# A turned mask set by a GpSimd select, router logits from extra product columns, and an order by ranks

### What is the reference?

```python
scores = einsum('bhqd,bhkd->bhqk', qh, kh) * scale            # first attention, 16 heads of 16
scores = where(mask, scores, -inf); attn = softmax(scores)    # mask: key <= query
...
attn = out * gate @ out_w                                     # second attention, not masked
x = _ln(src + attn, n1_g, n1_b)
xr = x.reshape(-1, d)
logits = xr @ moe_gate_w + moe_gate_b
top_v, top_i = top_k(logits, 2)
wts = softmax(top_v, axis=-1)
chosen = max(top_i, axis=-1)                                  # one expert per row
sel = outs of expert `chosen` (W1, layer norm, gelu, W2) 
moe = sel * sum(wts)
return _ln(x + moe, n2_g, n2_b)
...
scores = where(mask4, neg, scores); probs = softmax(scores)   # third attention, key <= query
```

### What was edited?

After it the causal mask is no longer put into X before `cross`; a new GpSimd step `later` sets the masked exponentials in pts to zero by a select over 16 heads x 128 columns, and `mix` waits for it. The router's logits are no longer computed from the transposed normalized x1: the router's weights, times the gain, are eight further columns of the products b_v and c_out (for c_out folded with w_out once, steps l_gain, l_turn, l_fold), and c_route corrects their sum by the mean and the root. `plan` ranks steps with an age for each part of the kernel and a bias for each kind of step (144 values; most are cut here). Wider tiles, waits and loads go with it.

```diff
         self.add(k("pool", "split"), 1.1, k("dve", "scores"))
         self.add(k("pe", "turn"), 0.14, k("pool", "split"), reader=k("act", "turn"))
         self.add(k("act", "turn"), 0.28, k("pe", "turn"))
-        self.add(k("pe", "cross"), 1.6 + s, k("act", "turn"), reader=k("act", "cross"))
+        self.add(k("pe", "cross"), 1.45, k("act", "turn"), reader=k("act", "cross"))
         self.add(k("act", "cross"), 2.1, k("pe", "cross"))
-        self.add(k("pe", "mix"), 1.1, k("act", "cross"), values, reader=k("act", "mix"))
+        if a != 1:
+            self.add(k("pool", "later"), 2.05, k("act", "cross"))
+        self.add(k("pe", "mix"), 1.1, k("act", "cross") if a == 1 else k("pool", "later"), values, reader=k("act", "mix"))
         self.add(k("act", "mix"), 0.6, k("pe", "mix"))
 
     def wait(self, key, *others):
@@ -143,13 +145,15 @@
     for k in range(E):
         s.add(sp("w_up", k), 0.33, sp("zero", ZEROS - 1), begin=84.0 + 4 * k)
     for k in range(E):
-        s.add(sp("w_down", k), 0.33, sp("zero", ZEROS - 1), begin=120.0 + 4 * k)
+        s.add(sp("w_down", k), 0.33, sp("zero", ZEROS - 1), dve("l_fold", 0), begin=120.0 + 4 * k)
     s.add(sp("rows", 0), 2.2, begin=24.0)
     s.add(sp("table", 0), 1.4, begin=150.0)
     s.add(dve("ids", 0), 0.9, sp("rows", 0), begin=60.0)
     s.line(0, [("pe", "w_fold", 0.9), ("dve", "w_fold", 0.45)])
     s.begin[pe("w_fold", 0)] = 14.0
     s.add(dve("z_fold", 0), 1.8, begin=18.0)
+    s.add(dve("l_gain", 0), 0.4, dve("z_fold", 0))
+    s.line(0, [("pe", "l_turn", 0.45), ("act", "l_turn", 0.6), ("pe", "l_fold", 0.8), ("dve", "l_fold", 0.7)], dve("l_gain", 0))
     for b in range(B):
         s.line(b, [("sp", "a_x", 0.33), ("dve", "a_stat", 0.95), ("pool", "a_rstd", 0.62), ("dve", "a_norm", 0.47), ("pe", "a_T", 0.23),
                    ("act", "a_T", 0.39), ("pe", "a_q", 0.95), ("dve", "a_q", 0.45)])
@@ -161,9 +165,9 @@
         s.core(b, 0, dve("a_q", b), act("a_kv", b), act("a_kv", b))
         s.line(b, [("pe", "b_o", 0.45), ("dve", "b_o", 0.65), ("pe", "b_oT", 0.23), ("act", "b_oT", 0.39), ("pe", "b_res", 0.87),
                    ("dve", "b_res", 0.45), ("dve", "b_stat", 0.95), ("pool", "b_rstd", 0.62), ("dve", "b_norm", 0.47),
-                   ("pe", "b_T", 0.23), ("act", "b_T", 0.39), ("pe", "b_v", 0.92), ("act", "b_v", 0.65)], act("mix", b, 0))
+                   ("pe", "b_T", 0.23), ("act", "b_T", 0.39), ("pe", "b_v", 0.97), ("act", "b_v", 0.85)], act("mix", b, 0))
         s.wait(dve("b_res", b), pool("a_bias", b))
-        s.wait(pe("b_v", b), dve("z_fold", 0))
+        s.wait(pe("b_v", b), dve("z_fold", 0), dve("l_gain", 0))
         s.add(pool("b_bias", b), 0.8, dve("b_norm", b), sp("rows", 0))
         s.add(sp("keep_x", b), 0.33, pool("b_bias", b))
         s.line(b, [("pe", "b_k", 0.87), ("act", "b_k", 0.8)], act("b_T", b))
@@ -171,10 +175,11 @@
         s.wait(dve("b_q", b), act("b_v", b))
         s.core(b, 1, act("b_qT", b), act("b_k", b), act("b_v", b))
         s.line(b, [("pe", "c_o", 0.45), ("dve", "c_o", 0.65), ("pe", "c_oT", 0.23), ("act", "c_oT", 0.39), ("pe", "c_gate", 0.87),
-                   ("act", "c_gate", 0.6), ("dve", "c_gate", 0.5), ("pe", "c_out", 0.87), ("dve", "c_out", 0.52), ("dve", "c_stat", 0.95),
-                   ("pool", "c_rstd", 0.62), ("dve", "c_norm", 1.1), ("pe", "c_x1T", 0.23), ("act", "c_x1T", 0.39),
-                   ("pe", "c_logits", 0.47), ("dve", "c_route", 1.3), ("pe", "c_place", 0.4), ("dve", "c_place", 0.45),
-                   ("pool", "c_scatter", 1.05)], act("mix", b, 1))
+                   ("act", "c_gate", 0.6), ("dve", "c_gate", 0.5), ("pe", "c_out", 0.87), ("dve", "c_out", 0.7), ("dve", "c_stat", 0.95),
+                   ("pool", "c_rstd", 0.62), ("dve", "c_norm", 1.1)], act("mix", b, 1))
+        s.line(b, [("dve", "c_route", 1.5), ("pe", "c_place", 0.4), ("dve", "c_place", 0.55), ("pool", "c_scatter", 1.05)], pool("c_rstd", b))
+        s.wait(pool("c_scatter", b), dve("c_norm", b))
+        s.wait(pe("c_out", b), dve("l_fold", 0))
         s.line(b, [("act", "c_sum", 0.22), ("dve", "c_sum", 0.85)], dve("c_route", b))
         s.wait(pool("c_scatter", b), dve("c_sum", b), *[sp("zero", k) for k in range(ZEROS)])
         s.wait(dve("c_sum", b), pe("c_out", b))
@@ -184,7 +189,7 @@
             s.wait(sp("a_x", b), sp("keep_x", u))
             s.wait(dve("a_norm", b), dve("c_out", u))
             s.wait(act("a_cT", b), pe("a_kv", u), sp("keep_c", u))
-            s.wait(act("a_T", b), pe("c_logits", u))
+            s.wait(act("a_T", b), dve("c_gate", u))
             s.wait(act("a_kv", b), pe("c_o", u))
             s.wait(dve("a_q", b), pool("c_scatter", u))
         if b >= CSLOTS:
@@ -265,7 +270,49 @@
...
+AGE = {"a": 4.5, "t": 3.0, "g": 8.75, "e": 5.0}
+BIAS = {
+    ("act", "a_T", None): -39.0, ("act", "a_cT", None): 5.0, ("act", "a_kv", None): -8.0, ("act", "b_T", None): 8.0, ("act", "b_k", None): -38.0,
...
+    ("pool", "later", 0): 66.0, ("pool", "later", 2): 21.0, ("pool", "split", 0): -41.0, ("pool", "split", 1): -38.0, ("pool", "split", 2): 35.0,
+    ("pool", "t_bias", None): -70.0, ("pool", "t_rstd", None): -12.0, ("pool", "t_rstd2", None): 40.0, ("sp", "a_c", None): 25.0,
...
+}
...
-    rest = {k: v - age * k[2] for k, v in rest.items()}
+    rest = {k: v - AGE[part_of(k)] * k[2] + BIAS.get((k[0], k[1], k[3]), 0.0) for k, v in rest.items()}
...
-(ORDER, NUMBER, BANK, EMPTIED, _), SPAN = plan(all_steps(), 0.1, 3.0)
+(ORDER, NUMBER, BANK, EMPTIED, _), SPAN = plan(all_steps(), 0.1)
...
-        w_vz = sb("w_vz", [P, C, D + H])
+        w_vz = sb("w_vz", [P, C, D + H + E])
         w_gate = sb("w_gate", [P, C, D])
-        w_out = sb("w_out", [P, C, D])
+        w_out = sb("w_out", [P, C, D + E])
...
+                elif name == "later":
+
+                    n = NUMBER[b, a]
+                    s.after("act", "cross", b, a)
+                    w = pts[n % 2].rearrange("p (h q) -> p h q", h=H)
+                    s.end(pool.affine_select(out=w, in_=w, compare_op=ALU.is_ge, fill=0.0, base=0, pattern=[[0, H], [1, P]], channel_multiplier=-1))
...
+                    s.after("dve", "c_norm", b)
...
-                    s.loaded(masks_turned, 16 * 12)
+                    s.loaded(masks_turned, 16 * 6)
                     causal(mask_bf)
...
-                if a != 1:
-                    causal(maskT_bf)
                 for g in range(4):
                     c, h = g // 2, g % 2
                     for r in range(4):
                         rows = slice(32 * r, 32 * r + 32)
                         pe.matmul(X[r][:, g * P:(g + 1) * P], sel[rows, g, :], maxT[n % 2][rows, :],
-                                  start=(a == 1), stop=True, skip_group_check=True)
...
-                s.after("act", "cross", b, a)
+                if a == 1:
+                    s.after("act", "cross", b, a)
+                else:
+                    s.after("pool", "later", b, a)
...
-                    s.end(project(m[:, 0:D + H], xT[u], w_vz))
+                    s.after("dve", "l_gain", 0)
+                    s.end(project(m[:, 0:D + H + E], xT[u], w_vz))
...
-                    s.end(project(m[:, 0:D], qT[u], w_out))
-                elif name == "c_x1T":
-                    s.after("dve", "c_norm", b)
-                    s.end(transposes(m, halves(x1[u][:, 0:D])))
-                elif name == "c_logits":
-                    s.after("act", "c_x1T", b)
-                    s.end(project(m[:, 0:E], oT[u], w_route))
+                    s.after("dve", "l_fold", 0)
+                    s.end(project(m[:, 0:D + E], qT[u], w_out))
+                elif name == "l_turn":
+
+                    s.loaded(weights0, W0_ALL)
+                    s.end(transposes(m, [w_out[:, c, k * P:(k + 1) * P] for k in range(C) for c in range(C)]))
+                elif name == "l_fold":
+
+
+                    s.after("act", "l_turn", 0)
+                    s.after("dve", "l_gain", 0)
+                    for c in range(C):
+                        for k in range(C):
+                            pe.matmul(m[:, c * E:(c + 1) * E], w2_all[:, (k * C + c) * P:(k * C + c + 1) * P], w_vz[:, k, D + H:], start=(k == 0), stop=(k == C - 1))
+                    for k in range(C):
+                        pe.matmul(m[:, 2 * E:3 * E], ones[:, :], w_vz[:, k, D + H:], start=(k == 0), stop=(k == C - 1))
+                    for k in range(C):
+                        ins = pe.matmul(m[:, 3 * E:4 * E], col_b[:, k:k + 1].broadcast_to([P, P]), w_route[:, k, :], start=(k == 0), stop=(k == C - 1))
+                    s.end(ins)
...
-                    s.after("pe", "c_logits", b - SLOTS)
+                    s.after("dve", "c_gate", b - SLOTS)
...
+                    act.copy(raw[u], m[:, D + H:D + H + E])
...
+                elif name == "l_turn":
+                    m = filled("l_turn", b)
+                    s.end(act.copy(w2_all[:, 0:2 * D], m))
...
+                elif name == "l_gain":
+
```

(78 more changed lines are left out.)

### Where does the old version spend its time?

The page is one execution under the profiler, slowest core; times in us unless marked ns, Lnnn a source line. Parts: engine busy times, 40 slices in busy tenths (PEclk is TensorE's granted clock), DMA queues, the critical chain, the costliest instruction groups (busy, mean ns, idle before and its releaser), DMA issues.

```text
span 684.2 us, 20065 instructions
## 1 busy us (share of the span) xinstructions
PE 618.1 (90%) x7944; PEld 471.3 (69%) x7944; DVE 444.7 (65%) x1309; ACT 370.3 (54%) x835; POOL 267.7 (39%) x646
## 2 busy tenths in 40 slices
PE   3999999999899999999978899999937899989996
PEld 3877777888778777788856566665824566766664
DVE  2636665578873555556888588666758766888543
ACT  1655545655446555565521667677762556665443
POOL 5243232222240222211231475666458855443322
PEclk9999999999999999999988999999977799999998
DMA  7998954651210200000115747454031111010000
GB/s 195 316 298 289 305 184 155 199 159 20 70 57 17 73 17 10 17 25 2 43 47 159 231 138 199 132 155 120 29 109 33 34 32 50 27 55 3 17 18 31
DMA packets 63316, 69.60 MB, mean 102 GB/s; under 512 B 10480, under 2 KB 55160, under 8 KB 63224
## 3 DMA queue, kind: packets, MB, share of 16 engines
q1 hardware_dynamic: 60728, 63.81, 30.3%
q0 software_dynamic: 1536, 4.33, 2.0%
q10 hardware_dynamic: 960, 0.20, 0.1%
HBM read 40.83 MB, written 30.47 MB: 104 GB/s over the span
## 4 chain that ended last, share of the span: by engine, by line
PE 72%; ACT 10%; DVE 5%; POOL 4%; issue 4%; DMA 4%; ACTq 1%; POOLq 0%; SPq 0%; DVEq 0%
PE ps L889 18%; PE ps L881 9%; PE ps L896 9%; PE ps L958 8%; PE ps L939 7%; PE ps L971 7%; PE ps L1093 5%; ACT pts L1157 5%; PE ps L1083 4%; PE ps L917 3%; PE ps L954 2%; ACT arenas L1226 2%; DMA x_keep<-arenas 1%; DMA arenas<-in_x 1%; DVE negmax L1304 1%
## 5 line engine op out<-in xcount | busy, mean ns | idle before, releaser
L1304 DVE TENSOR_REDUCE negmax<-ps 128x16 f32<-128x2048 f32 x48 | 109.9, 2290 | 63.9 <-PE ps L939 63.9
L1157 ACT ACTIVATE pts<-ps 128x1024 f32<-128x1024 f32 x96 | 93.1, 1022 | 69.5 <-PE ps L958 69.2
L881 PE MATMUL ps<-ident,arenas 128*128 128x128 f32 x452 | 74.7, 280 | 17.4 <-ACT arenas L1246 11.8
L881 PEld LDWEIGHTS ps<-ident,arenas 128*128 128x128 f32 x452 | 53.7, 143 | 35.6 <-ACT arenas L1246 12.2
L784 POOL TENSOR_TENSOR rstd<-mv,minus_half 128x1 f32<-128x1 f32 x64 | 37.0, 578 | 84.9 <-DVE mv L1270 84.5
L800 POOL CAST parts<-negmax 128x16 bf16<-128x16 f32 x48 | 10.2, 212 | 140.2 <-DVE negmax L1304 140.2
L1093 PE MATMUL ps<-w,arenas 128*128 x176 | 42.8, 387 | 4.0 <-ACT arenas L1226 3.5
L958 PE MATMUL ps<-arenas 32*128 32x128 f32 x960 | 44.4, 302 | 0.0
L954 PE MATMUL ps<-maxT,sel 32*128 32x128 bf16 x768 | 44.3, 218 | 0.0
L1093 PEld LDWEIGHTS ps<-w,arenas 128*128 128x128 f32 x176 | 32.0, 190 | 15.5 <-issue 11.9
L1083 PE MATMUL ps<-w,arenas 128*128 x88 | 41.3, 596 | 0.4 <-DVE arenas L1453 0.2
(11 more groups left out here) (330 smaller groups left out, 1518.6 us busy)
## 6 DMA issues: line engine op xcount, KB each, us to landing
sorted_x<-zeros SPq DMA_DIRECT2D x29, 528.0 KB, 5.9
arenas<-table SPq DMA_DIRECT2D x22, 388.5 KB, 3.3
w<-in_w SPq DMA_DIRECT2D x16, 512.0 KB, 4.9
arenas<-sorted_x SPq DMA_DIRECT2D x22, 132.0 KB, 2.5
sorted_x<-arenas SPq DMA_DIRECT2D x22, 128.0 KB, 2.4
c_in<-in_ctx SPq DMA_DIRECT2D x16, 128.0 KB, 2.9
table<-in_b SPq DMA_DIRECT2D x1, 2048.0 KB
pts<-cT_keep SPq DMA_DIRECT2D x16, 128.0 KB, 2.7
```

What stands on the lines that cost most here:

```text
L881: last = pe.transpose(dst[:, n * P:(n + 1) * P], x, ident[:, :])
L1157: ins = act.activation(pts[n % 2][:, k * 8 * P:(k + 1) * 8 * P].rearrange("p (a k) -> p a k", a=2), x_all4[:, 2 * k:2 * k + 2, :], ACT.Exp ...
L1304: s.end(dve.tensor_reduce(negmax[n % 2][:, :, :], x_all4.rearrange("p r (g k) -> p r g k", g=4), AX.X, ALU.max, negate=True))
```

### What were the times without the change?

| what | value |
|---|---|
| time, median of 3 runs (lowest to highest) | 683.42 us (682.62 to 684.45) |
| the profiled execution: time / span | 685.89 / 684.2 us |
| TensorE busy (matmul) | 618.1 us, 90% |
| VectorE busy | 444.7 us, 65% |
| ScalarE busy | 370.3 us, 54% |
| GpSimd busy | 267.7 us, 39% |
| mean granted TensorE clock | 0.968 |

### What was predicted before the run?

TensorE was taken to set the pace in both attention stretches. 683.4 - 12.5 (mask) - 13 (transpose and logits) + 3 (added work) = 661, less 5 for the order: 656 us, 8 times in 10 between 645 and 669.

### Faster or slower?

The kernel now needs 3.7% less time.

The changed kernel took 658.97 us (median of 4 runs, 655.21 to 661.10) against 683.64 us for the kernel before (682.62 to 684.45): ratio 0.9634, 95% interval 0.9588 to 0.9680. It is faster by 3.7%. The profiled execution took 655.21 us, the shortest of the four. Ratios leave out one run of the kernel before (693.03 us, beside the second four experiments) that was in a slower state.

A forecast was written before the change was run, and what follows sets the result against it.

The forecast's parts named there:

- work taken off TensorE: Both attention stretches and router: removing mask products (12.5 us) and x1 transpose with logits product (13 us), adding 3 us.
- the new order: Whole kernel, mostly at changes of stage: searched ranks win 5 us of TensorE's 66 us idle time.
- The mask's part: Attention blocks: dropping 512 turned-mask products over 32 blocks saves 11.5 to 14.1 us, counted as 12.5.
- the mask's removal shortens the last stretch: Third attention: the mask leaves the cycle of four shared PSUM banks, 0.36 us of the chain each time.
- GpSimd's load: At 550 to 600 us GpSimd goes from 24.5 to perhaps 39 of 50 us, still under TensorE.
- its delay as covered: Select between exponential and mix: other blocks' work fills TensorE meanwhile, which the two pts buffers allow.
- The forecast's way to the slower side: Last 16 blocks: select at twice its price makes GpSimd the pace, 16 times 2 us exposed, about 690 us; slower 0.08.

The follow-up runs named there:

- the second four experiments: Ranks alone, mask's edit ranked, logits' edit ranked, whole work ranked again, each against the kernel before on another chip: ratios 0.9647, 0.9731, 0.9632, 0.9656.

### Why was the prediction right in its time and wrong in its reasons?

The time was forecast at 656 us in 645 to 669, faster; it came out at 658.97 us, ratio 0.9634 against the kernel before. The sum behind it does not hold, and that its time came out so near is luck: it gave 22.5 us to work taken off TensorE, of which either edit brought at most 3.6 us in any pair of kernels that differ in it, and 5 us to the new order, which alone brought 24. Both edits together, under searched orders, brought nothing (0.9634 and 0.9656 against 0.9647 for the order alone).

**The main cause is the order.** The ranks are the ages and biases by which the scheduler picks the next step. With ranks alone, found by a search for the unchanged steps, and with the mask and the logits as they were, the kernel took 660.9 us, ratio 0.9647 (0.9595 to 0.9700). With everything but the ranks it took 698.4 us, ratio 1.0200, slower than before. The forecast gave the order 5 us; alone, it gave 3.5% or 24 us. On the changed work it is the difference between 1.0200 and 0.9634, some 39 us. Of the 26.3 us by which ranks alone shortened the profiled span, 21.9 were TensorE's idle time (66.1 us before, 44.2 after). A part of it is one wait of 10.5 us at the start of the third attention, where TensorE was busy 0.52 of 10 us: the longest such wait became 1.9 us, and over 70 us around that place TensorE was busy 58.0 us in place of 50.6.

**"Work taken off TensorE should shorten the span nearly one for one" failed.** It was argued from a busy share of 48.92 of 50 us. The page's sum did fall by 22.3 us, where 22.5 were forecast, but that too holds some luck: with both edits and the old order it fell by 13.0 (618.1 to 605.1), and between two kernels with ranks from the same search, the one without and the one with both edits, by 17.7 (613.7 to 596.0). The mask's part, put at 12.5 us, was 3.8 to 8.2 us of busy time in the four pairs of kernels that differ in it. And busy time is not the bound. With the mask's edit alone the kernel took 692.0 us, with the logits' alone 690.7, both slower than before; with both edits and the old order, TensorE was busy 13.0 us less and idle 24.4 us more. Each engine runs its steps in a fixed order, so a shorter step can end in a wait where the next one is not ready. The scheduler also makes another order for lighter steps, and by its own planned length the old rule's order got worse for the logits (673.2 to 677.0 us) and better for the mask (661.5). How much of the idle time comes from the new orders is not shown, as the lighter steps in the order of before were not run. With ranks searched for each work, the ratios were 0.9731 for the mask's edit, 0.9632 for the logits', 0.9656 for both with ranks from another search, against 0.9647 without either: the mask's edit gained nothing, and the logits' 0.6 us without the select and 3.6 with it, each time with orders that differ as well.

**The step that the mask's removal shortens the last stretch failed in sign.** It had been read from the chain, 0.36 us for each block. From the first gather for the third attention to the end, the kernel before needed 181.6 us and the changed kernel 184.7, and of the nine kernels measured with at most one select for each block, the five with the select had 184.7 us or more there and every kernel without it 181.6 us or less. In the time of the whole kernel, the one with the select was the slower in all four pairs that differ in the mask's edit, by 2.7 to 7.7 us; in the pair with the old logits and fitted ranks (660.9 and 666.7 us) no runs overlap. The forecast priced the select's own length rightly (at most 2.4 us, measured 2.03), and GpSimd's load rightly as below TensorE's, but took its delay as covered and left out what it does to VectorE. In the third attention VectorE is the near second engine (42.60 of 50 us at 550 to 600 us, from 34.84), and its operations on two SBUF inputs take longer beside GpSimd's: one of 0.29 us took 1.43 us under a select. Over that stretch, such operations took 12.2 to 24.6 us more than at their shortest in the five kernels with the select, 6.1 to 11.9 in the four without. The Trainium skill, page "SBUF — State Buffer", section "Who interferes with whom", states that a VectorE instruction with two SBUF inputs contends with a GpSimd instruction that reads SBUF; the trace agrees (1.43 us in place of 0.29). One with a single SBUF input was not longer (0.42 us under the same select, as its median). The delay that the forecast took as covered was not: with each select issued twice, in the same order, the stretch grew by another 25.0 us, 1.6 for each of its 16 blocks, and VectorE's busy time in it by 5.8. For the first select, how much of the longer stretch is this contention and how much the later product with the values, which waits for the select, was not separated.

**The forecast's way to the slower side** was a select at twice its price, that makes GpSimd pace the last blocks: about 690 us. The doubled select gave 697.5 us, so that sensitivity was there. But only 25.0 of the 43.7 us that the profiled span grew lay in the last 16 blocks; 17.9 lay ahead of the list of tiles, in the first two attentions, which the forecast had left out.

**What stays open.** The changed kernel reaches its list of tiles, at the end of the router, at 342.7 us, 12 us sooner than the same work under ranks from my search (354.6), with a longer middle; I did not find which biases do it. Each work has one searched order, so differences of a few us between ranked kernels can be the order's. Whether a select on the first attention alone would pay was not tried.

### What carries over to other kernels?

Where engines run long fixed programs made by a greedy list scheduler, tune the order first and judge each edit of the work only under an order fitted to it: here the logits' edit was 5.5 and 6.4 us slower under the old rule and 0.6 and 3.6 us faster under fitted orders, while the mask's edit was slower under either, by 2.7 to 7.7 us. A busy share of 90% and more does not show that an engine's work is the bound; compare busy and idle time before and after, as an edit that only turns one into the other is worth nothing. A planned length is no evidence of what an edit of the work is worth either. For an order alone it held roughly (31.1 us planned, 26.3 us measured in the span), but the plan put the mask's edit 15 us ahead of ranks alone (627.3 against 642.1), the chip put it 5.8 us behind. A part of the 15 us is a written cost: the edit lowers that of `cross` by 0.15 us more than the mask's 0.3, and also in the second attention, which has no mask. The plan knows no contention, and the profiled spans exceeded it by 11 to 21 us in the four kernels without the select and by 25 to 38 in the five with one for each block.

### What did the runs show of the hardware?

- A GpSimd select over 128x2048 32-bit numbers took 2.03 us (32 of them, 2.00 to 2.24).
- VectorE's rotary product of 128x128 took 0.29 us alone and up to 1.64 us with the mask's select and fitted ranks (median of the ten that write w from arenas 1.09 us, against 0.29 with ranks alone). The total of VectorE's busy time rose by 17.5 us with that edit (447.0 to 464.5) for the same 1309 instructions. The select is not the only cause of such waits: with ranks alone one of another 16 took 2.10 us, beside three GpSimd products of 128x256 that took 2.08 us together.
- In the 10 us at the start of the third attention in which TensorE was busy 0.52 us its granted clock was 0.71, and in the next 10 us, busy 6.86, it was 0.60: means between its levels of 1.2 and 2.4 GHz (0.5 and 1.0). Under the fitted ranks three windows there, busy 6.56, 8.79 and 5.03 us, had 0.82, 0.84 and 0.67.
